# Post-norm transformer layer: unsplit four-byte weight composition, stages written out one batch ahead, loads issued up front

## What was changed

The composition becomes one four-byte product per chunk, and the splitting of the primitives falls away on all engines. The primitives stay whole in SBUF (`wid` holds all 32 chunks), every load is issued at the start, x of all batches is kept, and the normalised x is written straight to where it stays. Loops are written out. TensorE computes the scores of batch b+1 before attention of batch b; q and k are projected two batches ahead, and the 32 chunks are spread over slots by a table. The shapes of the scores, of the attention products and of the feed-forward part are as before. The second row of warming products is gone. Context is accumulated in one PSUM bank, and values and attention output share one.

```diff
-CB = 2 * CH // B
+PARTS = 8
+CB = 2 * CH // PARTS
+FIRST_CHUNKS = 4
+SLOT_CHUNKS = ((1, 3), (1, 3), (1, 3), (0, 4), (1, 3), (1, 3), (1, 3), (0, 0))
 # sync
-            batch(0)      # per batch: x of b+1 after v_ready(b); part b+2 after part b+1 landed
-            batch(1)      # and part b-2 was split
-            with sp.Fori(2, B - 2) as b:
-                batch(b)
-            batch(B - 2)
+            load_part(0)
+            sp.dma_start(xr[:, :, :], x_v).then_inc(resid_loaded, 16)
+            sp.dma_start(xT[:, 2:B, HALO:HALO + S], xt[:, 2:B, :]).then_inc(xrest_loaded, 16)
+            for i in range(1, PARTS):
+                load_part(i)
 # tensor
             def project(b):
+                if b == 0:
+                    pe.wait_ge(wqk_loaded, 16)
+                    pe.wait_ge(x0_loaded, 16)
+                else:
+                    pe.wait_ge(*((x1st_loaded, 16) if b == 1 else (xrest_loaded, 16)))
+                    pe.wait_ge(qk_placed, 2 * NQ * b)
+                if b >= 4:
+                    pe.wait_ge(x1T_split, b - 3)
+                xb = xT[:, b, HALO:HALO + S]
+                pe.matmul(k_ps(b), wqkT[:, 1, :], xb, start=True, stop=True).then_inc(qk_ready, 1)
+                pe.matmul(q_ps, wqkT[:, 0, :], xb, start=True, stop=True).then_inc(qk_ready, 1)
             def scores(b):
+                pe.wait_ge(qk_placed, 2 * NQ * (b + 1))
+                for m in range(BLOCKS):
+                    if b > 0 and m % HALF == 0:
+                        pe.wait_ge(shifted, 2 * (b - 1) + m // HALF + 1)
...
             def attend(b):
+                pe.wait_ge(p_turned, 2 * (b + 1))
+                pe.wait_ge(v_placed, NQ * (b + 1))
...
-                    pe.matmul(w_ps, narh[:, c, :], high, start=(start and c == 0), stop=False, skip_group_check=True)
-                    pe.matmul(w_ps, narh[:, c, :], low, start=False, stop=False, skip_group_check=True)
-                    mm = pe.matmul(w_ps, narl[:, c, :], high,
-                                   start=False, stop=(stop and c == CB - 1), skip_group_check=True)
+            def compose(count):
+                for c in range(done_chunks[0], done_chunks[0] + count):
+                    if c % CB == 0:
+                        pe.wait_ge(nar_scaled, c // CB + 1)
+                        pe.wait_ge(wid_loaded[c // CB], 16)
+                    if c == CH:
+                        pe.wait_ge(w1_split, 1)
+                    mm = pe.matmul(w_ps, nar[:, c, :], wid[:, c, :], start=(c % CH == 0), stop=(c % CH == CH - 1),
+                                   skip_group_check=True)
...
-            def batch(b, first=False, mid=False, last=False):
-                scores(b)
-                if not (isinstance(b, int) and b < 2):
-                    turn_x1(b - 2)
-                if not last:
-                    project(b + 1)
...
-                    compose(b, start=mid, stop=last)
-                    project_out(b - 1)
-                if not last:
-                    values(b + 1)
...
-                    keep_warm(7, WARM - 2)
...
-                attend(b)
+            scores(0)
+            project(1)
+            compose(FIRST_CHUNKS)
+            for b in range(B):
+                if b + 1 < B:
+                    scores(b + 1)
+                if b >= 1:
+                    project_out(b - 1)
+                if b >= 2:
+                    turn_x1(b - 2)
+                compose(SLOT_CHUNKS[b][0])
+                if b + 1 < B:
+                    values(b + 1)
+                else:
+                    pe.wait_ge(shifted, 2 * B)
+                    ff_in(0, 0)
+                    ff_in(0, 1)
+                if b == 0:
+                    pe.wait_ge(rowb_made, 1)
+                attend(b)
+                if b + 2 < B:
+                    project(b + 2)
+                compose(SLOT_CHUNKS[b][1])
 # scalar
-            (split_wide and split_narrow of every part)
+            for b in range(B):
+                exponentials(b, 0)
+                exponentials(b, 1)
...
+                if b >= 2:
+                    copy_x1T(b - 2)
+                if b + 1 < B:
+                    place_v(b + 1)
+                if b + 2 < B:
+                    place_qk(b + 2)
 # vector
-            (split_wide of half of every part)
+            for b in range(B):
+                shift(b)
+                if b >= 1:
+                    normalise(b - 1)
+                turn_p(b, 0)
+                if b >= 1:
+                    add_residual(b - 1)
+                turn_p(b, 1)
+                if b >= 1:
+                    moments(b - 1)
...
+                if b >= 2:
+                    split_x1T(b - 2)
+            normalise(B - 1)
+            add_residual(B - 1)
 # gpsimd
-            (split_parts of every part; the copy of x1 to x1_all)
+            def scale_part(i):
+                cs = slice(i * CB, (i + 1) * CB)
+                pool.wait_ge(nar_loaded[i], 16)
+                pool.tensor_tensor(nar[:, cs, :], nar[:, cs, :],
+                                   wcol[:, cs].unsqueeze(2).broadcast_to([P, CB, D]),
+                                   ALU.mult).then_inc(nar_scaled, 1)
```

More of the change, by code:

```diff
@@ L212, in block_kernel @@
         mv2_made = sem("mv2_made")
+        var2_eps = sem("var2_eps")
         rstd2_made = sem("rstd2_made")
@@ L295, in _ @@
         def _(pe):
+            done_chunks = [0]
             def project(b):
[L298 to L301, removed]
+                if b == 0:
[9 more added lines that the diff above has]
+                pe.matmul(q_ps, wqkT[:, 0, :], xb, start=True, stop=True).then_inc(qk_ready, 1)
             def values(b):
-                if not (isinstance(b, int) and b == 0):
+                if b == 0:
+                    pe.wait_ge(wv_loaded, 16)
+                    pe.wait_ge(xT_cleared, 2)
+                if b >= 1:
                     pe.wait_ge(v_placed, NQ * b)
+                if b >= 2:
+                    pe.wait_ge(z_added, b - 1)
                 for m in range(NWIN):
@@ L310, in values @@
                         mm = pe.matmul(v_ps[QB * u:QB * (u + 1), m * NQ * HD:(m + 1) * NQ * HD],
-                                       xT[:, m * QB:(m + 1) * QB], wvT[:, u, :], start=True, stop=True)
+                                       xT[:, b, m * QB:(m + 1) * QB], wvT[:, u, :], start=True, stop=True)
                 mm.then_inc(v_ready, 1)
             def scores(b):
[L316 to L326, removed]
+                if b == 0:
+                    pe.wait_ge(masks_made, 2)
+                    pe.wait_ge(kx_cleared, 1)
@@ new lines, in attend @@
+                pe.wait_ge(v_placed, NQ * (b + 1))
+                if b == 0:
+                    pe.wait_ge(vx_ones, 2 * NQ)
+                else:
+                    pe.wait_ge(normalised, b)
+                for m in range(BLOCKS):
+                    for j in range(NQ):
+                        o = cx_ps[QB * j:QB * (j + 1), m * NQ * (HD + 1):(m + 1) * NQ * (HD + 1)]
+                        for w in range(2):
+                            mm = pe.matmul(o, pT[:, m, j, w, :], vx[:, b % 2, m + w, j, :, :],
+                                           start=(w == 0), stop=(w == 1))
@@ L348, in attend @@
                 mm.then_inc(attended, 1)
             def project_out(b):
[L351 to L357, removed]
+                if b == 0:
+                    pe.wait_ge(rowb_made, 1)
+                else:
+                    pe.wait_ge(z_added, b)
+                pe.wait_ge(v_placed, NQ * min(b + 2, B))
@@ L364, in turn_x1 @@
             def turn_x1(b):
-                if not (isinstance(b, int) and b == B - 1):
-                    pe.wait_ge(normalised, b + 2)
-                pe.wait_ge(x1_made, 2 * b + 2)
+                if b == 0:
+                    pe.wait_ge(ident_loaded, 16)
+                else:
+                    pe.wait_ge(x1T_split, b)
+                pe.wait_ge(qk_placed, 2 * NQ * min(b + 4, B))
+                pe.wait_ge(x1_made, b + 1)
                 for t in range(TILES):
-                    mm = pe.transpose(yt_ps[:, t * P:(t + 1) * P], x1[:, t, :], ident[:, :])
+                    mm = pe.transpose(xt_ps[:, t * P:(t + 1) * P], x1[:, b * TILES + t, :], ident[:, :])
@@ L458, in ff_out, with ff_tile @@
                 return mm
-            def group(g):
-                ff_in(g, 0)
-                ff_in(g, 1)
-                for i in range(2):
-                    ff_in(g, i + 2)
-                    if i == 0:
-                        pe.wait_ge(zz_made, g)
-                    ff_out(g, i)
-                ff_out(g, 2)
-                ff_out(g, 3).then_inc(ff_ready, 1)
-            ff_in(0, 2)
+            def ff_tile(g, t, i):
+                pe.wait_ge(h_done, FI * g + i + 1)
+                return pe.matmul(fl_ps[t], hT[:, i, t * P:(t + 1) * P], w2[:, i, :],
+                                 start=(i == 0), stop=(i == FI - 1))
+            pe.wait_ge(warm_made, 1)
```

(183 more changed lines are left out.)

397 lines of the change are left out of this document (130 added, 267 removed).

## What the kernel has to compute

```python
def attn(x, w_qkv, b_qkv, w_out, b_out):
    q, k, v = split(x @ w_qkv.T + b_qkv)                       # 16 heads, hd = 8
    scores = einsum('bhqd,bhkd->bhqk', q, k) / sqrt(hd) + sliding_mask(S)   # |i - j| <= 8
    ctx = einsum('bhqk,bhkd->bhqd', softmax(scores), v)
    return ctx.reshape(B, S, D) @ w_out.T + b_out

def compose(logits, A, B):                                     # 32 primitives, rank 64; top_k = 32, all of them
    w = softmax(top_k(logits))
    return einsum('k,kir,kro->io', w, A_sel, B_sel)

x = layernorm(x + attn(x, ...))
W1, W2 = compose(fc1_logits, fc1_A, fc1_B), compose(fc2_logits, fc2_A, fc2_B)
x = layernorm(x + gelu(x @ W1) @ W2)
```

## Baseline

| | |
|---|---|
| median of 3 runs | 136.53 us (134.29 to 138.29) |
| span of the profiled execution | 132.3 us (its own time is not listed apart from the three runs) |
| TensorE products / VectorE / ScalarE / GpSimd busy | 116.8 / 99.1 / 90.3 / 73.3 us |
| same, in 72 to 84 us | 10.99 / 10.51 / 10.34 / 8.99 us |
| same, in 104 to 112 us | 7.84 / 3.50 / 3.14 / 3.72 us |
| first scores; scores of the second batch start | 7.69; 22.94 us |
| last attention product ends; last feed-forward product ends | 101.3; 127.3 us |
| first three loads of the wide primitives, on the chain of waits | 10.02, 6.76, 5.74 us |
| TensorE's waits: for x (L300), for x1 (L370) | 3.4 us; 3.2 us in 7 waits |

### Its profile

The page is one execution under the profiler, slowest core; times in us unless marked ns, Lnnn a source line. Parts: engine busy times, 40 slices in busy tenths (PEclk is TensorE's granted clock), DMA queues, the critical chain, the costliest instruction groups (busy, mean ns, idle before and its releaser), DMA issues.

```text
span 132.3 us, 5341 instructions
## 1 busy us (share of the span) xinstructions
PE 116.8 (88%) x2163; PEld 96.8 (73%) x2164; DVE 99.1 (75%) x232; ACT 90.3 (68%) x163; POOL 73.3 (55%) x91
## 2 busy tenths in 40 slices
PE   6984789979889999998998999999899999999940
PEld 2563558868768777886886888779688988999940
DVE  6528984887997899699999969969996425554581
ACT  4370899889899779959979995995757416151500
POOL 4203595877399398568738939875705363030341
PEclk9999779999999999999999999999999999999997
DMA  3579883947670164076039210000000000202022
GB/s 94 141 226 333 253 292 97 339 125 289 142 286 24 48 208 185 0 182 259 1 94 258 95 32 13 0 0 0 0 5 7 0 0 2 79 0 79 5 79 79
DMA packets 13713, 14.38 MB, mean 109 GB/s; under 512 B 1152, under 2 KB 9088, under 8 KB 13696
## 3 DMA queue, kind: packets, MB, share of 16 engines
q1 hardware_dynamic: 12832, 13.97, 33.7%
q10 hardware_dynamic: 864, 0.17, 0.7%
HBM read 13.09 MB, written 1.05 MB: 107 GB/s over the span
## 4 chain that ended last, share of the span: by engine, by line
PE 25%; issue 19%; POOL 19%; DMA 17%; ACT 8%; DVE 4%; SPq 3%; POOLq 2%; DVEq 0%; ACTq 0%
DMA wid<-in_wide 17%; POOL widl L851 7%; PE ps L456 5%; PE ps L392 3%; PE ps L394 3%; POOL x L870 3%; PE ps L393 3%; POOL x L867 3%; PE ps L491 3%; POOL narw L844 2%; ACT widh L557 2%; PE ps L383 1%; PE ps L381 1%; PE ps L382 1%; ACT qx L525 1%
## 5 line engine op out<-in xcount | busy, mean ns | idle before, releaser
L322 PE MATMUL ps<-kx,qx 128*128 128x192 f32 x128 | 29.0, 344 | 1.4 <-ACT qx L525 0.7
L322 PEld LDWEIGHTS ps<-kx,qx 128*128 128x128 f32 x128 | 19.4, 191 | 5.8 <-issue 1.3
L851 POOL TENSOR_TENSOR widl<-wid,widh (+1 forms) x8 | 19.2, 2395 | 6.0 <-ACT widh L557 5.3
L700 DVE STREAM_TRANSPOSE pT<-pr 128x512 f32<-128x512 f32 (+1 forms) x24 | 20.4, 875 | 1.3 <-ACT pr L545 1.0
L854 POOL TENSOR_TENSOR narl<-narw,narh 128x512 fp32r<-128x512 f32 x8 | 11.8, 1470 | 14.3 <-ACT narh L564 14.3
L557 ACT ACTIVATE widh<-wid 128x1024 fp32r<-128x1024 f32 (+1 forms) x16 | 16.8, 1053 | 4.0 <-DMA wid<-in_wide 3.9
L539 ACT ACTIVATE vx<-ps 32x288 f32<-32x288 f32 x32 | 13.5, 423 | 7.4 <-DVE cx L708 6.8
L525 ACT ACTIVATE qx<-ps,bqm,qm 128x256 f32<-128x256 f32 x32 | 15.4, 566 | 2.5 <-PE ps L301 2.5
L661 DVE TENSOR_REDUCE top<-ps 128x8 f32<-128x384 f32 x32 | 16.2, 546 | 0.5 <-PE ps L324 0.3
L324 PE MATMUL ps<-band_bf,ident_bf 128*128 128x192 bf16 x64 | 15.7, 246 | 0.0
L663 DVE TENSOR_TENSOR pr<-ps,top 128x768 f32<-128x768 f32 x16 | 15.3, 957 | 0.5
(11 more groups left out here) (87 smaller groups left out, 212.5 us busy)
## 6 DMA issues: line engine op xcount, KB each, us to landing
wid<-in_wide SPq DMA_DIRECT2D x8, 1024.0 KB, 6.3
nar<-in_narrow SPq DMA_DIRECT2D x8, 256.0 KB, 3.4
xT<-in_x_t SPq DMA_DIRECT2D x8, 128.0 KB, 3.5
out<-yo SPq DMA_DIRECT2D x3, 256.0 KB, 2.3
out<-yo SPq DMA_DIRECT2D x2, 128.0 KB, 1.8
wqkT<-in_w_qk_t SPq DMA_DIRECT2D x1, 128.0 KB, 2.1
band_f<-c_band SPq DMA_DIRECT2D x1, 72.0 KB, 2.6
wvT<-in_w_v_t SPq DMA_DIRECT2D x1, 64.0 KB, 2.6
```

What stands on the lines that cost most here:

```text
L322: pe.matmul(o, qx[:, m, :, :], kx[:, :, m * QB:m * QB + KW], start=True, stop=False)
L700: dve.transpose(pT[:, u, blocks, :, :, :].rearrange("p n j w q -> p (n j w q)"), pr[:, u, g, :].rearrange("p g k -> p (g k)")).then_inc(p_ ...
L851: pool.tensor_tensor(wide(widl, b, 1), wide_loaded(b, 1), wide(widh, b, 1), ALU.subtract).then_inc(wide_low[1], 1)
```

## Forecast, written ahead of the run

TensorE was taken to set the pace in the attention batches. From 136.5 us, -5 for the start, +8 for longer periods and +6 for the end gave about 145 us, range 138 to 150 us.

## Measured

The kernel now needs 14.7% more time.

The changed kernel takes 154.7 us (153.44 to 156.62), the kernel before 136.2 us; the ratio is 1.147, 95% interval 1.139 to 1.156. It is slower by 14.7%, above the range that was stated. The ratios here are of fast executions alone, while the times given are medians of all of a kernel's executions, so that the two do not divide out exactly. The profiled execution spans 151.7 us instead of 132.3 us.

What follows compares the result with a forecast made beforehand.

Steps and rivals of the forecast that it cites:

- The main cause: Attention batches: q and k projected after attention expose ScalarE's placing; period about 12.7 us instead of 11.2, +8 us.
- a wait of 1.4 us: Every attention batch: TensorE waits about 1.4 us, as only three chunks (2.6 us) stand between projection and scores.
- The unsplit composition: Composition on TensorE: one four-byte product per chunk is no gain, four chunks per batch cost 0.6 us more.
- The end: Last scores to end of last attention: batch 7 waits behind batch 6's chain, 17 us instead of 11, +6.
- The feed-forward part: After the attention batches: claimed unchanged, with no term in the sum.
- The step that failed: Start: loads no longer wait for one another, batch 1 projected early; third batch's scores some 5 us sooner.
- The rival: Attention batches and start: TensorE hides the placing, start gains over 5 us; about 132 us; faster by over 2%: 0.10.

## Review

### Why the prediction was wrong in its size

It forecast slower, 145 us, as 136.5 - 5 + 8 + 6; measured was 154.7 us, 14.7% over the kernel before.

- **The main cause was named rightly.** The prediction said that projecting q and k after attention, with only three chunks of composition behind it, exposes ScalarE's placing (1.93 + 1.92 us) and stretches the period from 11.2 to 12.7 us. Measured: 12.78 us, scores to scores, and 65.1 us instead of 56.2 us over five periods, +8.9 against +8 forecast; 1.1 us of that is a stand of TensorE that the prediction did not have. The main cause of the slowdown is this order: with the projection put ahead of attention (and the splitting of the turned x1 moved along on VectorE), no work added or taken away, the kernel took 145.7 us, 7.8% over the kernel before instead of 14.7%, and its period was 11.69 us. That is about half of the slowdown.
- **Its reasoning was one step short.** It saw a wait of 1.4 us behind TensorE's work. It is a closed chain through seven steps on three engines (scores, output projection, residual, turning of the probabilities, attention, projection, placing). With the composition cut to a quarter of its columns the one period at full clock still took 12.77 us, and even filling the slot with four chunks instead of three left it at 12.78 us (64.56 to 77.34 us in the changed kernel's trace). So the chain, not TensorE's work, sets it.
- **The unsplit composition** was called no gain, 0.6 us more per batch. On TensorE it is 0.7 us. In time it is nothing: alone in the kernel before it gave a ratio of 0.996 (0.990 to 1.002), as GpSimd, freed of the splitting, no longer keeps TensorE waiting for x1 (3.2 us before, 0.2 us then).
- **The end** was put at 17 us instead of 11 from the last scores to the end of the last attention. Measured: 16.3 instead of 10.8 us. The feed-forward part was as long as before.
- **The step that failed is the start.** "The third batch's scores should start some 5 us sooner", since the loads no longer wait for one another and batch 1 is projected early - they started 4.7 us later (39.12 instead of 34.37 us). That term is -5 in the sum and measured +4.7, and it is nearly the whole miss: 4.7 + 8.9 + 5.6 + 0.2 = 19.4 us of span, where 9 was forecast. What stood in its place: up to the second batch's scores the changed kernel is indeed ahead, but by 2.2 us and not 5 (20.77 instead of 22.94 us), although TensorE waits 4.1 us for the output weights, issued behind more loads, before its first scores, and runs at half clock until 14.3 us. The next period then takes 18.35 us instead of 11.43. An estimate from the rows gives its parts: 12.8 us of the ring, 4.4 us in which TensorE stands in the first attention with no wait in the program, and about 1.1 us that the half clock from 31.4 to 38.2 us costs the products behind it (from the projection's first product to the composition's 1.87 us instead of 0.97 in a period at full clock, and from there to the scores 4.22 instead of 3.99). The ring alone takes 1.35 of the 2.2 us back, so even without the stand the third scores would have come only about 0.8 us sooner.
- **A term was missing: TensorE's stands in attention.** They are 4.4, 1.1 and 1.3 us, 6.8 of the 19.4 us, and the sum has nothing for them. One lies in the start, one in the last of the five periods, one in the end, whose 5.6 us come close to the 6 that were forecast with 1.3 us of this in them: that agreement is in part luck.
- **How much of the start the loads explain:** most of it up to the third scores, little in the whole. With all but the first two of the eight parts of the primitives issued only after the first attention these scores started at 35.7 us and the kernel took 151.3 us (12.4% over before); with the start of the loads rearranged as well, at 35.2 us and 151.9 us (12.9%). Either way they start 0.8 to 1.4 us later than in the kernel before, not 5 sooner, and a further stand of 1.2 to 1.6 us in a later attention takes part of the gain. With both the rearranged start and the moved projection the kernel took 147.1 us (8.3%), no better than with the projection moved alone.
- **The rival**, that the lightly loaded ScalarE lets TensorE hide the placing and the start gains more than 5 us, was wrong in both halves: the waits for the placing are 5.9 us, and the start loses 4.7 us.

The Trainium skill, "TensorE: Matmul & The Clock Gate", section "What's actually happening", says that the array's clock depends on how busy the engine has been and is 1.2 GHz when it was idle. By that rule less work can cost time, and the runs agree: with three quarters of the composition's columns left out the mean granted clock fell from 0.963 to 0.861 and the kernel took 167.3 us instead of 154.7.

Open stays the remaining 7.8% of the kernel with the projection moved. By the same points of time as above (span 144.4 against 132.3 us) the third scores start 3.5 us later, five periods take 2.7 us more, and from the last scores to the end of the last attention it takes 5.8 us more, as attention of the batch before and three chunks now stand behind them. In that run too 6.3 us are stands. Open is also why TensorE stands 5.5 to 8.0 us in attention in every variant of the changed order. All 24 stands in these traces end 1.2 to 1.6 us after an instruction load of 16,384 bytes has landed, which points to such loads coming late; the burst of data loads lengthens the first stand (4.4 us, and 2.1 us without it). But each of these kernels has 17 such loads, and writing out TensorE's loop in the kernel before, with 16 of them, made no such stand (ratio 1.000, 0.994 to 1.006), so what sets the few apart that do was not shown.

### What to carry to other kernels

Before moving a stage ahead, write down the ring that its result must travel (which product, which engine places it, which product reads it) and add up its rows: if the ring is longer than the busiest engine's work per round, it sets the period, and work taken off or put beside it changes nothing, or costs time, where the clock falls with it. Place a producer so that the longest other work stands between it and its reader; here one exchange of two stages was worth 6.9 points of 14.7. Count a gain from earlier loads only when the trace shows what else goes through the same queue first, and what small load the first product waits for; and take from a head start what the longer ring will use up of it.

### What the runs showed of the hardware

- Less work on TensorE made the kernel slower, 167.3 against 154.7 us: the granted clock fell to half nine times before the last product, against twice with the whole composition.
- A DMA issue can hold its engine long: 768 KB of x for batches 2 to 7 took 10.2 us to issue, behind the residual x and the primitives' first part in the same queue, against 0.4 us for 128 KB in the same trace.
- TensorE stood 0.4 to 4.9 us in the middle of a run of small products with no wait in the program, 24 times in six kernels of one order, and went on each time 1.2 to 1.6 us after a 16,384-byte instruction load had landed. Three places are common to all six: after 692 or 693, 2,962 or 2,963, and 3,468 recorded instructions of TensorE.
- One four-byte product of 512 columns took 0.86 us at full clock (two passes, 0.43 us apart), against 0.69 to 0.71 us for three rounded ones.
